# Attention scores without stacked copies: 32-row products per head, shared PSUM banks, and a residual added on TensorE

**Profiler page.** How to read it: one execution, slowest core, us unless ns; L and a number is a source line. 1 busy time by engine, 2 the same in 40 slices (tenths; PEclk the granted TensorE clock), 3 DMA queues, 4 the chain that set the end, 5 groups by cost and what they waited for, 6 DMA issues and landing times.

```text
span 243.4 us, 3693 instructions; the slowest of 8 cores (231.3 to 243.4 us)
## 1 busy us (share of the span) xinstructions
PE 197.2 (81%) x1430; PEld 154.2 (63%) x1430; DVE 124.6 (51%) x231; ACT 94.4 (39%) x160; POOL 86.5 (36%) x65
## 2 busy tenths in 40 slices
PE   5179909979759819799988996469998599999994
PEld 5159707857348317467786764247676499999992
DVE  1485404663423617433637899336556562566323
ACT  8138513473504505453432543205630353553110
POOL 2253974733313405310300088800814603045000
PEclk9758976997958977979999997758999679999999
DMA  5993999981913944944419718930004005560002
GB/s 73 325 340 104 193 174 254 169 238 28 184 15 58 182 93 76 130 57 75 57 43 170 200 38 181 148 89 1 4 3 149 23 5 187 195 217 5 0 0 86
DMA packets 12689, 27.81 MB, mean 114 GB/s; under 512 B 1664, under 2 KB 4736, under 8 KB 12672
## 3 DMA queue, kind: packets, MB, share of 16 engines
q1 hardware_dynamic: 12528, 27.56, 51.6%
q10 hardware_dynamic: 144, 0.01, 0.1%
HBM read 17.61 MB, written 0.52 MB: 75 GB/s over the span
## 4 chain that ended last, share of the span: by engine, by line
PE 52%; DMA 23%; DVE 10%; issue 5%; SPq 4%; ACT 3%; POOL 1%; POOLq 0%; ACTq 0%
DMA stack_k<-stage_k 10%; DMA W_raw<-weights 9%; PE PS L920 6%; PE PS L813 6%; PE PS L814 6%; PE PS L909 6%; PE PS L817 5%; PE PS L781 5%; PE PS L782 5%; PE PS L783 5%; PE PS L880 4%; DMA x_in<-x 4%; SPq L563 3%; DVE W L1062 3%; DVE x_in L1057 2%
## 5 line engine op out<-in xcount | busy, mean ns | idle before, releaser
L523 POOL TENSOR_TENSOR W<-W_raw,W 128x1024 fp32r<-128x1024 f32 x21 | 53.8, 2571 | 60.4 <-ACT W L670 39.4
L880 PE MATMUL PS<-stack_k,stack_q 96*128 96x512 f32 (+1 forms) x64 | 23.3, 458 | 24.9 <-issue 12.3
L728 ACT ACTIVATE PT<-PS 128x512 f32<-128x512 f32 (+3 forms) x64 | 31.1, 516 | 31.1 <-PE PS L914 22.0
L813 PE MATMUL PS<-xTH,W 128*128 128x256 f32 (+1 forms) x112 | 34.1, 329 | 1.6 <-ACT xTH L680 1.6
L814 PE MATMUL PS<-xTH,W 128*128 128x256 f32 (+1 forms) x112 | 33.7, 325 | 0.0
L909 PE MATMUL PS<-stack_q,stack_k 100*128 100x256 f32 x128 | 28.2, 332 | 3.5 <-ACT stack_q L711 2.9
L880 PEld LDWEIGHTS PS<-stack_k,stack_q 96*128 96x128 f32 x64 | 11.7, 226 | 28.8 <-issue 14.4
L1100 DVE TENSOR_REDUCE m_cols<-PS 128x1 f32<-128x512 f32 x32 | 20.6, 685 | 17.0 <-PE PS L880 17.0
L909 PEld LDWEIGHTS PS<-stack_q,stack_k 100*128 100x128 f32 x128 | 21.2, 207 | 11.8 <-ACT stack_q L711 5.4
L670 ACT ACTIVATE W<-W_raw 128x1024 fp32r<-128x1024 f32 x20 | 21.0, 1057 | 19.0 <-DMA W_raw<-weights 18.8
L813 PEld LDWEIGHTS PS<-xTH,W 128*128 128x128 f32 x112 | 23.9, 213 | 3.8 <-issue 2.1
(11 more groups left out here) (98 smaller groups left out, 323.2 us busy)
## 6 DMA issues: line engine op xcount, KB each, us to landing
W_raw<-weights SPq DMA_DIRECT2D x29, 512.0 KB, 5.9
stack_k<-stage_k SPq DMA_DIRECT2D x24, 256.0 KB, 7.3
stack_q<-stage_q SPq DMA_DIRECT2D x24, 128.0 KB, 4.8
x_in<-x SPq DMA_DIRECT2D x2, 256.0 KB, 6.0
x_in<-x SPq DMA_DIRECT2D x1, 512.0 KB, 8.5
V<-rows SPq DMA_DIRECT2D x1, 512.0 KB, 14.0
out<-x_in SPq DMA_DIRECT2D x2, 256.0 KB, 2.1
C_raw<-ctxT SPq DMA_DIRECT2D x1, 256.0 KB, 8.0
```

Source lines behind the costliest of these rows:

```text
L523: engine.tensor_tensor(low(name, 0, WIDE), raw(name), high(name, 0, WIDE).bitcast(F32), ALU.subtract).then_inc(wL_ready[LOAD_ENGINE[n]], 1)
L728: nc.scalar.activation(PT[:, slot(u, k), 2 * pair:2 * pair + 2, q0:SHARE], PS[:, S_BANKS[n % 2], :].rearrange("p (h n) -> p h n", h=2)[:, ...
L813: nc.tensor.matmul(dst, high(w, at, P), xTH[:, k, 0:n], start=k == 0, stop=False)
L880: mm = nc.tensor.matmul(PS[:, M_BANKS[n % 3], a * keys:(a + 1) * keys], stack_q[0:STACK, u % RING, h + a, q * P:(q + 1) * P], stack_k[0:ST ...
```

**Old kernel.**

- time, median of 3 runs: 240.72 us (240.11 to 241.32)
- profiled execution, slowest core: 243.4 us span (cores 231.3 to 243.4)
- TensorE busy: 197.2 us (81%), 1430 matmuls
- VectorE / ScalarE / GpSimd busy: 124.6 / 94.4 / 86.5 us
- DMA: 27.81 MB, of which 17.61 MB are read from HBM
- the chain that ended last: PE 52%, DMA 23%, DVE 10%, issue 5%, SyncE's queue 4%, ACT 3%

**Reference program.**

```python
x = x + self_attention(_layernorm(x))          # not masked; biases on q, k, v and out
x = x + cross_attention(_layernorm(x), ctx)    # keys and values from a 128-wide context, causal mask
x = x + ffn(_layernorm(x))                     # exact gelu
...
q = hidden_states @ wq.T + bq
k = hidden_states @ wk.T + bk
v = hidden_states @ wv.T + bv
attn = _ring_attention(split(q), split(k), split(v))   # softmax(q k^T / sqrt(32)) v
...
scores = jnp.einsum('bhqd,bhkd->bhqk', qh, kh) * inv_sqrt_d
scores = jnp.where(causal, scores, jnp.finfo(scores.dtype).min)
attn = jax.nn.softmax(scores, axis=-1)
...
h = jax.nn.gelu(jnp.einsum('lne,he->lnh', x, proj1) + proj1_bias, approximate=False)
out = jnp.einsum('lnh,eh->lne', h, proj2) + proj2_bias
```

**Modification.**

- The stacking copies, the stage and stack tiles and their semaphores go. Q and K are written as high and low halves with each head on its own 32 partitions (qs, ks; a ring of four units), and the host no longer permutes the weights' columns.
- M and S are formed by three matmuls of 32 rows for each head, issued for three or four heads in turn, each head on its own rows of the array and into its own bank. The maximum is taken off by a fourth matmul with a constant that holds one -1 per head (minus) against the turned maxima (tops). In cross attention the mask is added by eight matmuls per key tile of 32x32.
- PSUM is divided anew: banks 0 to 3 for the scores (S, one per head, two key tiles at a time, 64 activations of 512 elements become 32 of up to 1024), banks 4 to 7 shared in turn by everything else. M goes in bursts of 3, 3 and 2 (query tile, head) pairs; in unit 1 in bursts of a whole query tile, and bursts (1, 1) and (2, 2) go to the scores' banks.
- The sums and values of a unit are first copied to SBUF by ScalarE (lift) and then inverted and multiplied there.
- The second residual's query tile 1 is added by TensorE (x against the identity, into the projection's bank); statistics are taken from PSUM and ScalarE writes the sum back. The norms after the first layer use another VectorE instruction, and epsilon is added on VectorE.
- x is loaded in four contiguous tiles instead of three pieces; TensorE's order is written out in full, and the other engines' orders are planned from it with new placements of the weights' casts.

```diff
...
-RING = 3
+RING = 4
...
-PE_ORDER = pe_order()
...
+WHOLE = {1}
+BURSTS = [[[(t, h) for h in range(HPG)] for t in range(QT)] if u in WHOLE else
+          [[(0, 0), (0, 1), (0, 2)], [(0, 3), (1, 0), (1, 1)], [(1, 2), (1, 3)]] for u in range(UNITS)]
+IN_SCORES = {(1, 1), (2, 2)}
+
+AHEAD = 2
+
+APART = set()
+
+SUMMED = {(1, 1)}
+
+
...
+PE_ORDER = [
...
+    ("V", 1), ("V", 2), ("turn", 0), ("S", 0, 0), ("K", 2), ("S", 0, 1), ("M", 1, 0), ("AV", 0, 0), ("AV", 0, 1),
+    ("AV", 0, 2), ("M", 1, 1), ("V", 3), ("turn", 1), ("S", 1, 0), ("M", 2, 0), ("AV", 0, 3), ("R", 0), ("K", 4),
+    ("S", 1, 1), ("M", 2, 1), ("AV", 1, 0), ("AV", 1, 1), ("Q", 3), ("M", 2, 2), ("AV", 1, 2), ("AV", 1, 3), ("R", 1),
+    ("K", 3), ("turn", 2), ("S", 2, 0), ("M", 3, 0), ("AV", 2, 0), ("S", 2, 1), ("M", 3, 1), ("AV", 2, 1),
...
+HIGH_ENGINE = {n: "vector" if n in (4, 5, 8, 14, 15, 19, 20, 21, 28) else "scalar" for n in range(len(LOADS))}
+LOAD_ENGINE = {n: "vector" if n in (0, 1, 3, 4, 6, 7, 8, 10, 13, 14, 21, 22, 23, 27) else "gpsimd" for n in range(len(LOADS))}
...
+RING_BANKS, UP_BANKS = (4, 5, 6, 7), 3
+
+
...
-        stage_q = sb("stage_q", [P, 3, 2, SHARE], F32R)
-        stage_k = sb("stage_k", [P, 2, 2, SEQ], F32R)
-        stack_q = sb("stack_q", [P, RING, HPG, SHARE], F32R)
-        stack_k = sb("stack_k", [P, RING, HPG, SEQ], F32R)
+        qs = sb("qs", [P, RING, 2, SHARE], F32R)
+        ks = sb("ks", [P, RING, 2, SEQ], F32R)
+        tops = sb("tops", [P, 2, SHARE], F32R)
+        minus = sb("minus", [P, P], F32R)
+        lifted = sb("lifted", [P, 2, 2, SHARE], F32)
...
-            def stack(u, is_k):
-
-                name = "QK"[is_k], u
-                if u >= RING:
-                    sp.wait_ge(s_full, S_INDEX["S", u - RING, KT - 1, 1] + 1)
-                sp.wait_ge(g_high, HIGHS[name] + 1)
-                stage, stacks = (stage_k, stack_k) if is_k else (stage_q, stack_q)
-                signal = (k_stacked if is_k else q_stacked)[u % RING]
-                for part, which in ((0, 0), (1, 0), (2, 1)) if is_k else ((0, 0), (2, 0), (1, 1)):
-                    if which:
-                        sp.wait_ge(g_done, DONE[name] + 1)
-                    sp.dma_start(stacks[part * HEAD:(part + 1) * HEAD, u % RING, :, :].bitcast(F32),
-                                 stage[:, u % (2 if is_k else 3), which, :].bitcast(F32)).then_inc(signal, DMA)
-
...
-            def high_QK(u, is_k):
-                name = "QK"[is_k], u
-                act.wait_ge(g_full, FULL[name] + 1)
-                back = 2 if is_k else 3
-                if u >= back:
-
-                    wait_stacked(act, u - back, is_k)
-                n = SEQ if is_k else SHARE
-                dst = (stage_k if is_k else stage_q)[:, u % back, 0, :]
+            def high_QK(kind, u):
+
+                act.wait_ge(g_full, FULL[kind, u] + 1)
+                dst, src = (ks[:, u % RING, 0, :], G((kind, u))) if kind == "K" else (qs[:, u % RING, 0, :], G((kind, u))[:, 0:SHARE])
                 if layer_of(u) == SELF:
-                    at = GROUPS * is_k + u
-                    nc.scalar.activation(dst, G(name)[:, 0:n], ACT.Identity, bias=cols[:, at:at + 1]).then_inc(g_high, 1)
+                    at = GROUPS * (kind == "K") + u
+                    nc.scalar.activation(dst, src, ACT.Identity, bias=cols[:, at:at + 1]).then_inc(g_high, 1)
                 else:
-                    nc.scalar.activation(dst, G(name)[:, 0:n], ACT.Copy).then_inc(g_high, 1)
+                    nc.scalar.activation(dst, src, ACT.Copy).then_inc(g_high, 1)
 
...
-            def copy_max(u):
-                n = S_INDEX["turn", u]
-                act.wait_ge(s_full, n + 1)
-                maxes = PS[STACK:STACKED, S_BANKS[n % 2], 0:SHARE].unsqueeze(1).broadcast_to([HPG, 2, SHARE])
-                for pair, signal in enumerate((max_first, s_done)):
-                    nc.scalar.activation(stack_q[STACK:STACKED, u % RING, 2 * pair:2 * pair + 2, :], maxes,
-                                         ACT.Copy).then_inc(signal, 1)
-
-            def exponentials(u, k, pair):
-                n = S_INDEX["S", u, k, pair]
-                act.wait_ge(s_full, n + 1)
-                back = KT * u + k - PT_SLOTS
-                if back >= 0:
-
-                    v, j = divmod(back, KT)
-                    if j < KT - 1:
-                        act.wait_ge(p_used, (KT - 1) * v + j + 1)
-                    else:
-                        act.wait_ge(g_full, FULL["O", v] + 1)
-                    if (v, max(j, 1)) in ADDS:
-                        act.wait_ge(p_added, ADDS.index((v, max(j, 1))) + 1)
-                q0 = first_query(u, k)
-                nc.scalar.activation(PT[:, slot(u, k), 2 * pair:2 * pair + 2, q0:SHARE],
-                                     PS[:, S_BANKS[n % 2], :].rearrange("p (h n) -> p h n", h=2)[:, :, q0:SHARE],
...
+            def spread_max(u):
+                act.wait_ge(g_full, FULL["turn", u] + 1)
+                nc.scalar.activation(tops[:, u % 2, :], G(("turn", u))[:, 0:SHARE], ACT.Copy).then_inc(a_done, 1)
+
+            def exponentials(u, k):
+                act.wait_ge(s_full, 2 * u + k // 2 + 1)
+                old = slot_before(u, k)
+                if old:
+                    wait_slot(act, *old)
+                    if (old[0], max(old[1], 1)) in ADDS:
+                        act.wait_ge(p_added, ADDS.index((old[0], max(old[1], 1))) + 1)
+                q0, half = first_query(u, k), k % 2 * SHARE
+                nc.scalar.activation(PT[:, slot(u, k), :, q0:SHARE], PS[:, 0:HPG, half + q0:half + SHARE],
                                      ACT.Exp, scale=SCALE).then_inc(s_done, 1)
 
-            def high_output(u, t):
-                if u not in HASTY:
-                    act.wait_ge(g_done, DONE["O", u] + 1)
-                    nc.scalar.activation(oTH[:, u % GROUPS, :], oT[:, u % 2, :], ACT.Copy).then_inc(oH_done, 1)
-                    return
-                own = slice(t * P, (t + 1) * P)
-                if t == 0:
-                    act.wait_ge(g_done, DONE["O", u] + 1)
-                else:
-                    act.wait_ge(m_done, M_INDEX["AV", u, KT - 1, t] + 1)
-                nc.scalar.activation(oTH[:, u % GROUPS, own], oT[:, u % 2, own], ACT.Copy).then_inc(oH_hasty, 1)
+            def lift(u):
+
+                act.wait_ge(g_full, FULL["O", u] + 1)
+                if u >= 2 and u - 2 not in HASTY:
+                    act.wait_ge(divided, DIVIDES[(u - 2,)] + 1)
+                nc.scalar.activation(lifted[:, u % 2, :, :], G(("O", u)).rearrange("p (h n) -> p h n", h=2),
+                                     ACT.Copy).then_inc(a_done, 1)
+
+            def high_output(u, t=None):
+                key, own = ((u,), slice(0, SHARE)) if t is None else ((u, t), slice(t * P, (t + 1) * P))
+                act.wait_ge(divided, DIVIDES[key] + 1)
+                nc.scalar.activation(oTH[:, u % GROUPS, own], oT[:, u % 2, own], ACT.Copy).then_inc(oH_done, 1)
+
+            def keep_sum(layer, t):
+
+                act.wait_ge(stats_done, xn_tile(layer + 1, t) + 1)
+                nc.scalar.activation(x_in[:, t, :], G(("Wo", layer, t)), ACT.Copy).then_inc(a_done, 1)
 
...
+            for h in range(HPG):
+                rows = slice(h * HEAD, (h + 1) * HEAD)
+                nc.scalar.activation(minus[rows, :], ident[rows, h * HEAD:h * HEAD + 1].broadcast_to([HEAD, P]), ACT.Copy,
+                                     scale=-1.0).then_inc(minus_ready, 1)
...
-            def scores_for_max(u, i):
-                n = M_INDEX["M", u, i]
-                if i == 0:
-                    wait_stacked(pe, u, True)
-                    wait_stacked(pe, u, False)
-                take_m_bank(n)
-                q, h, heads = maxima(u)[i]
-                keys = SEQ // heads
-                for a in range(heads):
-                    mm = nc.tensor.matmul(PS[:, M_BANKS[n % 3], a * keys:(a + 1) * keys],
-                                          stack_q[0:STACK, u % RING, h + a, q * P:(q + 1) * P],
-                                          stack_k[0:STACK, u % RING, h + a, 0:keys], start=a == 0, stop=a == heads - 1)
-                mm.then_inc(m_full, 1)
+            def add_x(layer, t):
+
+                if layer == 0:
+                    pe.wait_ge(bo_added, t + 1)
+                nc.tensor.matmul(G(("Wo", layer, t)), ident[:, :], x_in[:, t, :], start=False, stop=False)
+
+            def scores_free(item):
+
+                last = SCORES_BEFORE[item]
+                if last and last[0] == "S":
+                    pe.wait_ge(s_done, 2 * (2 * last[1] + last[2] + 1))
+                elif last:
+                    pe.wait_ge(g_done, max(DONE["m", last[1], pair] for pair in BURSTS[last[1]][last[2]]) + 1)
+
+            def head_rows(h):
+                return slice(h * HEAD, (h + 1) * HEAD)
+
+            def scores_for_max(u, b):
+
+                if b == 0:
```

(167 more changed lines are left out.)

837 lines of the change are left out of this document (433 added, 404 removed), and 15 rows, old and new, of the table PE_ORDER.

**Forecast.** TensorE was taken to bound the kernel wherever it has data, though around the change it often has none. Sum: 240.7 - 25.5 + 6 - 5 - 2 + 1 = 215 us, range 202 to 229 us.

**After the run.** Faster: a run takes 13.0% less time than it did.

| | before | after |
|---|---|---|
| time, median (4 runs each) | 241.02 us (240.11 to 243.25) | 209.66 us (209.19 to 210.1) |
| profiled execution, slowest core | 243.4 us | 208.0 us |
| TensorE busy, matmuls | 197.2 us, 1430 | 186.7 us, 2058 |
| TensorE idle (span less busy) | 46.2 us | 21.3 us |
| mean granted TensorE clock | 0.881 | 0.967 |

The ratio of after to before is 0.870 (95% interval 0.863 to 0.876): 31.4 us less.

What follows compares the result with a forecast made beforehand.

Steps and rivals of the forecast that it cites:

- The waits for the copies, 25.5 us: Two attention parts: TensorE's 25.5 us standing still for stacked copies of K, all on the last-ending chain, goes.
- 12.3 us are SyncE still handing out copies: Before the score matmuls: 12.3 us of TensorE's waiting, under "issue", is SyncE still handing out copies.
- A new wait for maxima and shared banks, 6 us: In place of the copy waits: TensorE waits 6 us for VectorE's maxima and a free bank of the shared four.
- Earlier x and loads and a higher clock, 5 us: Weights' loads no longer queue behind copies, fewer gaps keep the clock higher, x tiles come earlier: 5 us less together.
- The last norm and residual, 2 us: Last norm (2.57 us for one subtraction and multiplication beside a busy GpSimd) and last residual: about 2 us less.
- TensorE's own work, 1 us more: M and S matmuls cost the same if products on separate rows overlap, plus masks: some 1 us more.
- The rival: 32-row products that run one after another, 280 us: M and S: without overlap, eight units add over 60 us, ending near 280 us; chance of any slower kernel 0.05.

**Why the prediction was right, and where a step of it missed.**

The forecast was 215 us, in a range of 202 to 229 us; the kernel took 209.66 us after 241.02 us. The direction and the size came from the right part of the change, the stacking copies.

**The main cause is the bytes of the 48 stacking copies.** With only the copies left out of the kernel before, and its orders, banks and 1430 matmuls kept, it took 211.84 us, ratio 0.875 (0.866 to 0.884) where the whole change has 0.870 (0.863 to 0.876). With all 48 copies and their waits kept but 4 KB in each instead of 128 or 256 KB, it took 212.52 us. The whole copies moved 9.4 MB (27.56 MB on the queue less 18.12 MB with no copies) beside the weights, a copy of K landed after 7.3 us instead of 2.3 us, and TensorE stood still behind them. The weights landed later too: a load issued at 32.55 us, right behind copies, landed at 50.0 us. How the cost divides between late copies and late weights was not measured. The Trainium skill, in "DMA: Bandwidth & Descriptors" under "Issuing engines are not separate DMA queues", holds that DMAs of all issuing engines run on the same 16 DMA engines and interleave. Here SyncE issues both the copies and the loads, so the part on several issuing engines isn't tested; that copies take time of the same 16 engines agrees with the busy share of these, 51.6% with whole copies and 31.0% with thin ones at equal packets.

Point by point:

- *The waits for the copies, 25.5 us, go, and all of them lay on the chain that ended last.* Right in size: the score matmuls' waits fall to 1.5 us, and TensorE's idle time falls by 24.9 us, from 46.2 to 21.3 us. But the first stall, 6.4 us up to 36.3 us, was not on the chain; there the chain ran through the load of weights that landed at 50.0 us.
- *Of these, 12.3 us are SyncE still handing out copies.* Wrong as a mechanism: with the same 48 issues of about 0.59 us each and thin copies, this wait was 0.4 us. SyncE had issued the copies well before; they landed late. In the stall that ended at 90.33 us the last copy of Q had been issued at 80.88 us and landed at 90.2 us, and each of the three waits under "issue" ended 0.1 us after such a landing. And when copies were put back into the kernel after with no score matmul waiting for them, the time rose by 24 us to 233.5 us: latency between K and its scores isn't the only way they cost, the weights' loads wait as well (ScalarE's wait for weights went from 23.1 to 52.8 us).
- *A new wait for maxima and shared banks, 6 us.* Right in size, but it stood elsewhere. TensorE's waits of this kind in the kernel after add up to 5.7 us: 2.5 us at a projection of Q, whose bank still held a K; 2.0 us at a matmul that only keeps TensorE busy, for a bank of scores that ScalarE had not read; and 0.6 us each for maxima at the score matmuls and at the products with V. In both long ones ScalarE was late since it cast weights first that had only just landed, at 24.3 and 118.0 us. The score matmuls of the old kernel had waited 2.3 us for maxima already, so the new part is 3.4 us:

```profile
PE PS L880 <- DVE m_cols L1104: 2.3, 2, 2.0
```

The bursts of a whole query tile and those in the scores' banks keep this wait small, and with these taken back alone the kernel took 214.90 us.
- *Earlier x and loads and a higher clock, 5 us.* This is the term that was most undersized. TensorE's busy time fell by 10.5 us, from 197.2 to 186.7 us, though the matmuls rose from 1430 to 2058; the mean granted clock went from 0.881 to 0.967. If the busy time in each stretch of 2 us is multiplied by the clock granted in it, as an estimate of the work at full clock, the slowest cores have 176.8 us before and 180.1 us after. So the low clock cost 20.4 us before and 6.6 us after, 13.8 us less. The first norm gave 3.0 us besides, as TensorE's waits at the first transposes of x went from 6.7 to 3.7 us. With the copies left out of the old kernel the busy time fell by the same 10.5 us for the same 1430 matmuls. The clock went with the waits: it rose to 0.935 when only the copies were left out, and in before, products of 512 columns take 0.43 us after the stall that ends at 69.7 us (granted clock 0.50 up to 74.3 us, the 1.2 GHz level) and 0.23 us in undisturbed stretches. Three stretches of before that hold waits for the copies, with their us, the busy times of PE, PEld, DVE, ACT and POOL, and then the granted clock:

```profile
55.00:76.00 21.00, 16.70 (x98) 11.41 (x97) 6.80 (x9) 6.26 (x13) 5.46 (x3) 0.78 0.38 65
85.00:91.00 6.00, 0.67 (x2) 0.60 (x3) 0.94 (x2) 0.24 (x1) 0.00 (x0) 0.75 0.52 106
...
147.00:161.00 14.00, 7.58 (x58) 4.88 (x59) 7.15 (x20) 3.62 (x9) 10.09 (x5) 0.71 0.94 162
```

- *The last norm and residual, 2 us.* About right in size: the stretch from the last projection to the FFN went from 7.3 to 6.1 us, and with the new norms and the residual on TensorE taken back the kernel took 211.41 us, a difference of 1.8 us whose intervals overlap. But the step from 2.57 to 0.56 us for one subtraction and multiplication owes nothing to a new instruction, as it is the same one. Before, a cast on GpSimd ran beside it; after, none did. In the kernel with the old instruction put back everywhere none of them took over 0.55 us. The new instruction takes 0.74 us. The casts' new places are thus the likely cause; they were not taken back by themselves. First before, then after:

```profile
187.77 2.34 POOL L523 TENSOR_TENSOR W<-W_raw,W 128x1024 fp32r<-128x1024 f32 x1
187.84 2.56 DVE L1057 TENSOR_SCALAR x_in<-x_in,mv,rstd 128x512 f32<-128x512 f32 x1 [0.72 <-POOL rstd L607]
```

```profile
156.17 0.55 DVE L1185 TENSOR_SCALAR x_in<-x_in,mv,rstd 128x512 f32<-128x512 f32 x1 [0.45 <-POOL rstd L716]
```

- *TensorE's own work, 1 us more.* Too small: the work at full clock, estimated as above, goes from 177.7 to 180.7 us in the median over the eight cores, so it is 3 us. The old kernel without copies has 177.6 us, so this belongs to the new structure.
- *The rival: 32-row products that run one after another, 280 us.* It didn't happen. 24 products of 256 columns took 0.82 us, where in turn they would take 2.8 us. The Trainium skill, in "TensorE: Matmul & The Clock Gate" under "Part 3: Packing small matmuls — row/col tiling", states that matmuls placed on different 32-row groups run concurrently, with a speedup of 3.07 for four; 2.8 / 0.82 = 3.4 in this trace agrees roughly.

The forecast ended 5.3 us above the measured time. In the profiles the span of the slowest core fell by 35.4 us, 24.9 us of idle and 10.5 us of busy time (the timed medians differ by 31.4 us). The clock is the term that missed, 13.8 us where 5 us stood for it and the earlier loads together; TensorE's added work took some 2 us more than forecast and so hid a part of that.

What of the rest of the change? In the end the other parts together moved the time by about 2 us from the old kernel without copies, within the intervals. But they aren't idle: without the special bursts, the residual on TensorE and the new norms, the new structure took 220.6 us, 8.8 us more than the old one without copies and 10.9 us more than the whole change. So the new form has costs of its own, and these parts pay them back; more matmuls (3 us of work) and M's banks shared with everything else are the likely ones, the banks' share being argued and not measured. Of the 10.9 us the bursts with the orders kept are worth 5.2 us, the residual and norms about 2 us; the rest may come from orders that were planned anew when parts were taken back. What a kernel with 96-row stacks that are filled without DMA copies could reach wasn't tried.

**What to carry to other kernels.**

A copy inside SBUF shares the DMA engines with the loads, so count its bytes beside the weights' before asking where it waits; a wait put down to "issue" on the compute engine can be a copy that was issued long before and lands late. Test it with thin transfers: the same issues and waits with few bytes tell bytes from order in one run, though not late copies from late loads. And when a stall of TensorE is removed, count the matmuls that ran at the lower clock behind it as part of the gain: with the copies alone left out, the same matmuls took 10.5 us less of busy time, beside 23.0 us less of idle time.

**What the runs showed of the hardware that was not expected.**

- Heads one after another or in turn made no difference for 32-row products: 24 products in 0.82 us both ways, 208.4 us in all. Three neighbours in the queue on the same rows did not hinder the overlap.
- A burst costs much the same for two heads as for three: in after, the 6 products of 512 columns that start at 65.09 us take 0.89 us to the next start and the 9 that start at 61.68 us 0.79 us; 12 products for four heads took 0.90 us.

```profile
65.09 0.96 PE L985 MATMUL PS<-ks,qs 32*128 32x512 f32 x6
65.98 1.07 PE L1031 MATMUL PS<-PT,V 128*32 128x256 f32 x16
```

- Short packets were cheap here. The 48 thin copies are 6,912 packets (12,528 less the 5,616 without copies) and land in 2.1 to 2.3 us; they take the share of the DMA engines' time from 27.7% to 31.0%, where the same number of whole packets takes it to 51.6%.
